# Decay sums in one fp32r pass for the first 64 tokens of a chunk, and fp32r part products for expert pairs 26 to 29

### What is the reference?

```python
def _L0_attn_ref(x, ...):                 # state-space part, 4 heads
    ...
    log_dA = A * dt_
    cum = jnp.cumsum(log_dA, axis=2)
    ...
    ldm = cum[:, :, :, None, :] - cum[:, :, None, :, :]
    decay = jnp.exp(jnp.where(causal, ldm, -jnp.inf))
    scores = jnp.einsum('bcign,bcjgn->bcijg', C_, B_) * SSD_SCALE
    scores = jnp.repeat(scores, rep, axis=-1) * decay
    ...
def _L0_ffn_ref(x, ...):                  # 64 experts of width 64, top 8 of each token
    ...
    h = jax.nn.silu(jnp.einsum('td,edf->etf', xf, W_up))
    y = jnp.einsum('etf,efd->etd', h, W_down)
    routed = jnp.einsum('etd,te->td', y, cw)
    return (shared + routed).reshape(B, S, D)
...
x = x + s * silu(ffn(xn))
```

### What does the change do?

Decay sums. The first 64 tokens of a chunk only sum over the first 64 partitions, so the high parts of these go on partitions 0 to 63 and the low parts on partitions 64 to 127 of one operand (`da_pair`, `spread_pair`, `later_pair`). The two passes of 512 columns become three of 256 (4 heads by 64 tokens): one with both parts for the first 64 tokens, two for the last 64. GpSimd's two products of 512 per chunk become three of 256, VectorE gets two more small operations per sequence, and ScalarE four small ones at the start.

Down products. For pairs 26 to 29 ScalarE copies the weighted hidden values to a high part and GpSimd subtracts it to give a low part (3 buffers of each), and the one fp32 matmul becomes the three fp32r passes of `mm3`, with weights that GpSimd splits once at the start. A `prod` buffer of such a pair is free once its low part is made. The down weights are laid out in DRAM with the four split pairs last. No pair has its low part made by VectorE (`LOW_BY_VECTOR` is empty). Signals and lists of semaphores are left out below.

```diff
 RING = 3
-DEPTH = 7
+DEPTH, PARTS = 7, 3
+LOW_BY_VECTOR = []
+LOW_BY_POOL = [26, 27, 28, 29]
+SPLIT = sorted(LOW_BY_VECTOR + LOW_BY_POOL)
+HALF_P = P // 2
 BLOCKS = 4
...
         up_hi, up_lo = sb("up_hi", [P, NP + 1, P], F32R), sb("up_lo", [P, NP + 1, P], F32R)
+        NS = len(SPLIT)
+        ORDER = [p for p in range(1, NP + 1) if p not in SPLIT] + SPLIT
         dn = sb("dn", [P, NP, D])
+        dn_hi, dn_lo = sb("dn_hi", [P, NS, D], F32R), sb("dn_lo", [P, NS, D], F32R)
         ws_land = sb("ws_land", [P, D])
...
         later = sb("later", [P, P], F32R)
+        later_pair = sb("later_pair", [P, P], F32R)
+        upper_pair = sb("upper_pair", [P, HALF_P])
         minus_half = sb("minus_half", [P, J])
...
         da_hi, da_lo = sb("da_hi", [P, J, H], F32R), sb("da_lo", [P, J, H], F32R)
-        spread_hi, spread_lo = sb("spread_hi", [P, J, H, P], F32R), sb("spread_lo", [P, J, H, P], F32R)
+        da_pair = sb("da_pair", [P, J, H], F32R)
+        spread_pair = sb("spread_pair", [P, J, H, HALF_P], F32R)
+        spread_hi, spread_lo = sb("spread_hi", [P, J, H, HALF_P], F32R), sb("spread_lo", [P, J, H, HALF_P], F32R)
         cum = sb("cum", [P, 2 * J * H])
...
         prod = sb("prod", [P, DEPTH, T])
+        ph, pl = sb("ph", [P, PARTS, T], F32R), sb("pl", [P, PARTS, T], F32R)
         shared = sb("shared", [P, T], F32R)
...
         def after_use(eng, b, p):
-            if p >= DEPTH:
-                down_done.wait(eng, b, p - DEPTH)
+            q = p - DEPTH if p >= DEPTH else max(q for q in range(1, NQ) if (q - p) % DEPTH == 0)
+            b = b if p >= DEPTH else b - 1
+            if q in SPLIT:
+                wait_low(eng, b, q)
             else:
-                down_done.wait_previous(eng, b, max(q for q in range(NQ) if (q - p) % DEPTH == 0))
+                down_done.wait(eng, b, q)
+        def wait_low(eng, b, p):
+            if p in LOW_BY_POOL:
+                low_by_pool.wait(eng, b, LOW_BY_POOL.index(p))
+            else:
+                low_by_vector.wait(eng, b, LOW_BY_VECTOR.index(p))
+        def after_parts_use(eng, b, k):
+            if k >= PARTS:
+                down_done.wait(eng, b, SPLIT[k - PARTS])
+            else:
+                down_done.wait_previous(eng, b, SPLIT[max(m for m in range(NS) if (m - k) % PARTS == 0)])
+        def make_low(eng, b, p, done):
+            k = SPLIT.index(p)
+            high_ready.wait(eng, b, k)
+            after_parts_use(eng, b, k)
+            eng.tensor_tensor(pl[:, k % PARTS, :], prod[:, p % DEPTH, :], ph[:, k % PARTS, :].bitcast(F32),
+                              ALU.subtract).then_inc(done.sem, 1)
         def first(b):
...
                     da_step.wait(pool, b)
+                    if first(b) and j == 0:
+                        pool.wait_ge(s_halves, 1)
                     filled["between"].wait_previous(pool, b, j)
-                    for part, spread in ((da_hi, spread_hi), (da_lo, spread_lo)):
-                        pool.tensor_tensor(spread[:, j, :, :], upper[:, :].unsqueeze(1).to_broadcast([P, H, P]),
-                                           part[:, j, :].bitcast(F32).unsqueeze(2).to_broadcast([P, H, P]), ALU.mult)\
+                    for part, mask, spread in ((da_pair, upper_pair[:, :], spread_pair), (da_hi, upper[:, HALF_P:], spread_hi),
+                                               (da_lo, upper[:, HALF_P:], spread_lo)):
+                        pool.tensor_tensor(spread[:, j, :, :], mask.unsqueeze(1).to_broadcast([P, H, HALF_P]),
+                                           part[:, j, :].bitcast(F32).unsqueeze(2).to_broadcast([P, H, HALF_P]), ALU.mult)\
                             .then_inc(spread_ready.sem, 1)
...
                         add_residual(b - 1)
+                    if p - 3 in LOW_BY_POOL:
+                        make_low(pool, b, p - 3, low_by_pool)
                     mixer.advance(p)
...
             Mixer(enter(0)).advance(LAST)
+            for i in range(2):
+                pool.wait_ge(s_down[i], 16)
+            pool.tensor_scalar(dn_hi[:, :, :], dn[:, NP - NS:, :], 1.0, None, ALU.mult).then_inc(s_down_parts, 1)
+            pool.wait_ge(s_down_parts, 1)
+            pool.tensor_tensor(dn_lo[:, :, :], dn[:, NP - NS:, :], dn_hi[:, :, :].bitcast(F32), ALU.subtract)\
+                .then_inc(s_down_parts, 1)
             for b in range(NB - 1):
...
                     act.activation(shared[:, :], hid[:, :], ACT.Copy).then_inc(shared_high_ready.sem, 1)
+            def high(b, p):
+                k = SPLIT.index(p)
+                prod_ready.wait(act, b, p)
+                after_parts_use(act, b, k)
+                act.activation(ph[:, k % PARTS, :], prod[:, p % DEPTH, :], ACT.Copy).then_inc(high_ready.sem, 1)
...
                         activate(b, p)
+                    if p - 2 in SPLIT:
+                        high(b, p - 2)
                     if p == 1 and b:
...
             split_high(0, SPLITS[0][0], SPLITS[0][1])
+            for rows_of in (slice(0, HALF_P), slice(HALF_P, P)):
+                act.activation(later_pair[rows_of, :], upper[0:HALF_P, :], ACT.Copy, scale=-1.0, bias=1.0)
+                last = act.activation(upper_pair[rows_of, :], upper[0:HALF_P, 0:HALF_P], ACT.Copy)
+            last.then_inc(s_halves, 1)
             mixer.advance(WHEN["dt_exp"][0])
...
                     dve.tensor_tensor(da_lo[:, :, :], da[:, :, :], da_hi[:, :, :].bitcast(F32), ALU.subtract).then_inc(da_step.sem, 1)
+                    dve.tensor_copy(da_pair[0:HALF_P, :, :], da[0:HALF_P, :, :]).then_inc(da_step.sem, 1)
+                    dve.tensor_tensor(da_pair[HALF_P:P, :, :], da[0:HALF_P, :, :], da_hi[0:HALF_P, :, :].bitcast(F32),
+                                      ALU.subtract).then_inc(da_step.sem, 1)
                     dve.sem_inc(dt_step.sem, 1)
...
                         weigh(b, p)
+                    if p - 3 in LOW_BY_VECTOR:
+                        make_low(dve, b, p - 3, low_by_vector)
                     if p == 1 and b:
...
                     if first(b) and j == 0:
+                        pe.wait_ge(s_halves, 1)
                         pe.wait_ge(s_first_weights, BY_PE)
-                    spread_ready.wait(pe, b, 2 * j + 1)
-                    o = bank_of("between", j)[:, :]
-                    pe.matmul(o, later[:, :], spread_lo[:, j, :, :].rearrange("p h t -> p (h t)"), start=True, stop=False)
-                    pe.matmul(o, later[:, :], spread_hi[:, j, :, :].rearrange("p h t -> p (h t)"), start=False, stop=True)\
+                    spread_ready.wait(pe, b, 3 * j + 2)
+                    o = bank_of("between", j)[:, :].rearrange("p (h t) -> p h t", h=H)
+                    pe.matmul(o[:, :, 0:HALF_P], later_pair[:, :], spread_pair[:, j, :, :], start=True, stop=True)
+                    pe.matmul(o[:, :, HALF_P:], later[:, :], spread_lo[:, j, :, :], start=True, stop=False)
+                    pe.matmul(o[:, :, HALF_P:], later[:, :], spread_hi[:, j, :, :], start=False, stop=True)\
                         .then_inc(filled["between"].sem, 1)
...
                     return
-                k = p - 1
+                if p in SPLIT:
+                    k = SPLIT.index(p)
+                    wait_low(pe, b, p)
+                    if b == 0 and k == 0:
+                        pe.wait_ge(s_down_parts, 2)
+                    mm3(bank[Y_BANK][:, :], dn_hi[:, k, :], dn_lo[:, k, :], ph[:, k % PARTS, :], pl[:, k % PARTS, :],
+                        start=False, stop=False).then_inc(down_done.sem, 1)
+                    return
+                k = ORDER.index(p)
                 if b == 0 and k % HALF == 0:
...
     row = np.concatenate([a["L0_ffn_expert_biases"], a["L0_attn_dt_bias"], a["L0_attn_A_log"]])
+    order = [p for p in range(E // 2) if p + 1 not in SPLIT] + [p - 1 for p in SPLIT]
     arrays = {
...
         "w_up": a["L0_ffn_W_up"].reshape(2, E // 2, D, F).transpose(2, 1, 3, 0).reshape(D, E * F),
-        "w_down": a["L0_ffn_W_down"].reshape(2, E // 2, F, D).transpose(2, 0, 1, 3).reshape(2 * F, (E // 2) * D),
+        "w_down": a["L0_ffn_W_down"].reshape(2, E // 2, F, D)[:, order].transpose(2, 0, 1, 3).reshape(2 * F, (E // 2) * D),
         "ws_up": np.concatenate([a["L0_ffn_Ws_up"]] * 2, axis=1),
```

More of the change, by code:

```diff
@@ L245, in build @@
         s_setup = sem("setup_made")
+        s_down_parts = sem("down_weight_parts_made")
+        s_halves = sem("half_masks_made")
         s_pick = sem("pick_matrices_made")
@@ L261, in build @@
         dt_step, dt_exp = signal("dt_step_done", 8 + len(LN_ODD)), signal("dt_exp_ready", 1)
-        spread_ready = signal("spread_ready", 2 * J)
+        spread_ready = signal("spread_ready", 3 * J)
         cum_kept = signal("cum_kept", 1)
         grown_ready, decay_ready = signal("decay_from_start_ready", 1), signal("decay_ready", J)
-        da_step = signal("da_step_done", 3)
+        da_step = signal("da_step_done", 5)
```

(10 more changed lines are left out.)

### Where does the old version spend its time?

The page is one execution under the profiler, slowest core; times in us unless marked ns, Lnnn a source line. Parts: engine busy times, 40 slices in busy tenths (PEclk is TensorE's granted clock), DMA queues, the critical chain, the costliest instruction groups (busy, mean ns, idle before and its releaser), DMA issues.

```text
span 574.6 us, 8293 instructions
## 1 busy us (share of the span) xinstructions
PE 560.4 (98%) x2370; PEld 384.1 (67%) x2370; DVE 384.2 (67%) x937; ACT 304.2 (53%) x619; POOL 326.9 (57%) x402
## 2 busy tenths in 40 slices
PE   6979999999999999999999999999999999999996
PEld 5847766667566776667756677667766667566763
DVE  3998486774867658766677757676486765865543
ACT  3872465824566354752648337482465734475332
POOL 4368926387183852849535693547817386192950
PEclk9999999999999999999999999999999999999999
DMA  7454325442256422554233531543325532156320
GB/s 270 156 199 148 128 74 192 161 143 93 72 184 208 137 76 85 186 179 164 75 123 132 195 129 74 164 158 134 122 74 192 183 127 95 54 183 211 132 90 19
DMA packets 28893, 79.36 MB, mean 138 GB/s; under 512 B 3120, under 2 KB 9648, under 8 KB 28592
## 3 DMA queue, kind: packets, MB, share of 16 engines
q1 hardware_dynamic: 28128, 78.53, 38.8%
q10 hardware_dynamic: 720, 0.30, 0.2%
HBM read 75.67 MB, written 3.15 MB: 137 GB/s over the span
## 4 chain that ended last, share of the span: by engine, by line
PE 84%; ACT 6%; DVE 5%; issue 3%; POOL 1%; POOLq 0%; ACTq 0%; DVEq 0%
PE bank L1226 35%; PE bank L1059 11%; PE bank L1061 11%; PE bank L1060 11%; PE bank L1167 5%; DVE xc L904 3%; PE bank L1151 2%; PE bank L1178 2%; ACT xraw L658 1%; ACT L682 1%; PE bank L1135 1%; PE bank L1143 1%; PE bank L1130 1%; DVE prod L997 1%; ACT bank L718 1%
## 5 line engine op out<-in xcount | busy, mean ns | idle before, releaser
L1226 PE MATMUL bank<-prod,dn 128*128 128x512 f32 x512 | 246.7, 592 | 0.0
L997 DVE TENSOR_TENSOR prod<-bank,cwb 128x512 f32<-128x512 f32 x256 | 172.5, 683 | 88.8 <-ACT bank L718 80.8
L718 ACT ACTIVATE bank<-bank 128x512 f32<-128x512 f32 x264 | 146.7, 580 | 50.1 <-PE bank L1061 48.7
L1059 PE MATMUL bank<-xl,up_hi 128*128 128x512 f32 x264 | 147.4, 558 | 3.7 <-DVE prod L997 3.3
L1226 PEld LDWEIGHTS bank<-prod,dn 128*128 128x128 f32 x512 | 95.6, 189 | 56.1 <-issue 42.9
L1061 PE MATMUL bank<-xh,up_hi 128*128 128x512 f32 x264 | 104.1, 394 | 0.0
L1060 PE MATMUL bank<-xh,up_lo 128*128 128x512 f32 x264 | 103.7, 393 | 0.0
L510 POOL TENSOR_TENSOR spread_hi<-upper,da_hi 128x512 fp32r<-128x512 f32 x32 | 34.7, 1085 | 93.2 <-DVE da_lo L846 93.2
L521 POOL TENSOR_TENSOR mix<-decay,smask 128x512 f32<-128x512 f32 x32 | 42.2, 1318 | 71.0 <-DVE smask L927 70.8
L1059 PEld LDWEIGHTS bank<-xl,up_hi 128*128 128x128 f32 x264 | 49.9, 189 | 31.9 <-issue 16.1
L1060 PEld LDWEIGHTS bank<-xh,up_lo 128*128 128x128 f32 x264 | 50.1, 190 | 22.9 <-issue 20.1
(11 more groups left out here) (147 smaller groups left out, 797.0 us busy)
## 6 DMA issues: line engine op xcount, KB each, us to landing
cwb<-cw_rows SPq DMA_DIRECT2D x127, 512.0 KB, 4.2
x_tok<-x SPq DMA_DIRECT2D x8, 256.0 KB, 2.9
dn<-w_down SPq DMA_DIRECT2D x2, 1024.0 KB, 11.5
x_res<-x_t SPq DMA_DIRECT2D x8, 256.0 KB, 2.6
out<-S SPq DMA_DIRECT2D x8, 256.0 KB, 4.4
landing<-w_up SPq DMA_DIRECT2D x3, 512.0 KB, 8.1
cw_rows<-cws SPq DMA_DIRECT2D x16, 64.0 KB, 2.1
prod<-w_up SPq DMA_DIRECT2D x1, 512.0 KB, 6.2
```

The costliest lines, as they stand in the source:

```text
L718: act.activation(hid[:, :], hid[:, :], ACT.Silu).then_inc(u_read.sem, 1)
L997: dve.tensor_tensor(prod[:, p % DEPTH, :], u_bank(b, p)[:, :], cwb[:, i % BLOCKS, k % 2, :], ALU.mult)\
L1059: pe.matmul(out_, lhs_hi, rhs_lo, start=start, stop=False)
L1226: pe.matmul(bank[Y_BANK][:, :], dn[:, k, :], prod[:, p % DEPTH, :], start=False, stop=(p == NP))\
```

### How fast was the old version?

| | before |
|---|---|
| median of 3 executions | 576.22 us (576.13 to 577.62) |
| profiled execution: time, span | 576.34 us, 574.6 us |
| TensorE matmuls busy | 560.4 us (98% of the span) |
| TensorE weight loads busy (under the matmuls) | 384.1 us (67%) |
| VectorE / ScalarE / GpSimd busy | 384.2 (67%) / 304.2 (53%) / 326.9 us (57%) |
| granted TensorE clock | 9 in every slice (90% or more of full speed) |
| share of the chain that ended last | TensorE 84%, ScalarE 6%, VectorE 5%, issue 3%, GpSimd 1% |

### Faster or slower?

The kernel now needs 0.95% more time.

The changed kernel takes 582.45 us (median of 4 executions, 582.41 to 582.46), beside 576.92 us for the kernel before (4 executions, 576.13 to 577.92): a ratio of 1.0095, 95% interval 1.0075 to 1.0115. It is slower by 0.95%. The profiled execution spans 580.7 us, 6.1 us more than before.

What follows compares the result with a forecast made beforehand. The prediction took TensorE to bound the kernel and summed 576.2 - 5.0 (down products) - 2.9 (decay sums) + 2.4 (new waits) + 1.3 (start) = 572.0 us, with a range of 567.5 to 575.5 us.

Steps and rivals of the forecast that it cites:

- TensorE bounds the kernel, so what leaves its list counts nearly in full, unless a new wait eats it: Whole kernel: TensorE's matmuls are busy for 98% of the span, so work taken off it counts nearly in full.
- A split down product saves 0.155 us, 5.0 us in all: Down products: three fp32r passes at about 0.70 us replace one at about 0.86 us, for 32 products: 5.0 us gained.
- The decay sums save 0.09 us a chunk, 2.9 us in all: Decay sums: two passes of 0.235 us become three of 0.125 us, in each of 32 chunks: 2.9 us gained.
- 0.3 us of waiting a sequence, 2.4 us in all: Split down products: allowance for new waits, as pair 29's low part waits for a buffer, ScalarE and GpSimd: 2.4 us lost.
- 1.3 us more at the start: Kernel start: TensorE waits for a chain of four small ScalarE and two VectorE operations: 1.3 us lost.
- The strongest way to the other side: ScalarE's copies delay SiLUs, TensorE waits 1.3 us a sequence, decay sums gain nothing: 583.6 us; slower by over 0.3%: chance 0.08.

### Why the kernel became slower though the work on TensorE fell

The main cause, by experiment: GpSimd's new subtractions read two operands from SBUF, and while the first of them ran, VectorE's product of sigmoid and mask (a step of the routing), which also reads two from SBUF, did not finish. It took 1.45 us instead of 0.42 in each of seven sequences, and TensorE reached the transposes of the routing weights 1.05 us later: 7.4 us in all, more than the measured loss of 6.1 us between the profiled executions (574.6 and 580.7 us). One spare subtraction put at that place into the kernel before, with nothing else changed, held the product for 0.72 us and made each sequence 0.72 us longer (583.5 us, beside 578.0 for the kernel before); a fill of a spare buffer there, which reads nothing, cost nothing (577.9 us). The changed kernel with those subtractions cut to one column, which leaves the low part of the hidden values out of the four down products, and with ScalarE's copies, the waits and TensorE's passes kept, took 568.6 us, with the product back at 0.42 us.

The Trainium skill says this on its page "SBUF — State Buffer", section "Who interferes with whom": a VectorE instruction with two SBUF inputs contends with a GpSimd instruction that reads SBUF, not with one that only writes it, and the later one is blocked for the whole instruction. The traces agree: 1.45 us against 0.42 under the subtraction that had started 0.10 us earlier, 1.14 us under the spare one that had started 0.41 us earlier, 0.42 us under the fill, and 0.42 us for the sum (TENSOR_REDUCE), with a single input, that ran under the second subtraction. The held product ended 0.28 us after the subtraction in both cases.

Point by point:

- "TensorE bounds the kernel, so what leaves its list counts nearly in full, unless a new wait eats it." New waits did eat it: TensorE's matmuls fell by 5.3 us of busy time and its idle time grew by 11.4 us.
- "A split down product saves 0.155 us, 5.0 us in all." The price was right. With the subtractions cut to one column, the stretch that holds the four split products got 0.66 us shorter; the forecast says 0.62. In the changed kernel almost none of it is left (12.97 us, 13.00 before), because the first pass of pair 29 waits for its low part and starts 0.80 us after the pass before it instead of 0.23: 0.57 us.
- "The decay sums save 0.09 us a chunk, 2.9 us in all." Near: alone they made each later sequence 0.45 us shorter, 3.2 us in seven. In the whole change this is lost again: TensorE waits 0.5 us before the fourth chunk for ScalarE's exponentials.
- "0.3 us of waiting a sequence, 2.4 us in all." This is the step that failed. It stood for the new waits of the split products. It counted the wait for the low parts (0.57 us, for 0.3, with a subtraction of 1.28 us and not 1.04) and took GpSimd for free at that place, because it sat idle for 11.10 us there. Idle means that GpSimd had nothing to do, not that VectorE could spare what GpSimd's reads take away. The hold-up of VectorE's product, for which the sum had nothing, costs 1.05 us a sequence, and the wait for the exponentials 0.5 us.
- Those 0.5 us: the time steps' first operation took 1.09 us instead of 0.17, ending with the subtraction of pair 29. By the traces, GpSimd's mask products for the decay sums, then its sum of the residual, then VectorE's taps under that sum, and then ScalarE's exponentials come later for it: these start 6.71 us after the shared down product, 6.18 us with the decay sums alone. That chain is read from the traces; no run took this one hold-up away by itself. With all the subtractions cut to one column, that operation was back at 0.16 us and the wait fell from 0.5 to 0.16 us.
- "1.3 us more at the start." Wrong in sign. The small operations cost 0.1 us there in the profile of the changed kernel (the cumulative sums start at 27.1 us, 27.0 before); with the decay sums alone and with the subtractions cut to one column, which have the same small operations, they start at 27.4 and 27.5 us, and why is not shown. The first sequence gained 1.9 us. VectorE's three taps beside GpSimd's mask products took 3.04 us instead of 4.49, since those products are shorter now and each holds up a tap for less time; TensorE's wait there fell from 3.10 to 1.53 us. The same contention stood in the kernel before and was not read there.
- The strongest way to the other side, 583.6 us, lies near the measured 582.45, but by luck: it had TensorE wait 1.3 us a sequence because ScalarE's copies delay its SiLUs, and the decay sums gain nothing. With all the copies kept and the subtractions cut the kernel took 568.6 us. Its trace has 1.5 us more waiting of TensorE in all than that of the decay sums alone, which has no copies; the copies cost no more than that.

The sum as measured, by the spans: 574.6 us, less 1.9 in the first sequence, plus 7 x 1.15, gives 580.7 us. The 1.15 are +1.05 before the routing weights' transposes, nothing in the stretch of the split products, and +0.1 from there on, where the decay sums' own gain and the wait for the exponentials nearly cancel.

Waiting does not cure it. With pair 26's subtraction made to wait for the product, the product was back at 0.42 us, the next product of two SBUF operands took 1.25 us instead of 0.42, TensorE waited 0.97 us for it, and the kernel took 582.7 us.

### What carries over to other kernels?

Before GpSimd is given work at a place where it is idle, read which VectorE instructions run there, and count those with two SBUF inputs as held for up to the whole GpSimd instruction if that one reads SBUF too; operands in PSUM are safe by these traces (the weighted values, 0.68 us beside the subtractions). The signs stood in the profile before: GpSimd's mask products at 1.04 us alone and 1.49 beside VectorE's taps, and one product of VectorE (`S<-S,gate_t`) at 1.08 to 1.10 us beside the mask products, and 0.69 us in the last sequence, where GpSimd was idle. An engine off the critical path is worth moving work to only if it does not touch what the critical one's suppliers use. To price such a hold-up, put one spare operation of the same kind and size at that place, at the moment the real one would start: 0.41 us earlier or 0.10 us earlier than the product made the difference between 0.72 and 1.03 us.

### What did the runs show of the hardware?

The hold-up isn't only for two inputs. The time steps' first operation has one SBUF input of 128 x 16 values and an SBUF output, and took 1.09 us instead of 0.17 while a subtraction ran (`TENSOR_SCALAR dtr<-dtu`). The Trainium skill, page "SBUF — State Buffer", section "Who interferes with whom", lists tensor_scalar among the operations that can take the shared ports in a 2-port mode; the 1.09 us agree.

TensorE's clock can fall in or right after the wait of the first sequence. The profile of the kernel before has 3.10 us of TensorE waiting from about 30 us on, and a granted clock of 1.00 afterwards. The split products alone have the same wait (3.06 us) and this (busy time of TensorE's matmuls, its weight loads, VectorE, ScalarE and GpSimd, then granted clock, DMA share, GB/s):

```profile
33.00:39.00 6.00, 5.79 (x10) 3.22 (x11) 5.96 (x9) 1.23 (x4) 5.83 (x5) 0.50 0.41 140
```

the kernel before with the fill, with a wait of 3.06 us too:

```profile
33.00:39.00 6.00, 5.85 (x15) 3.53 (x16) 5.96 (x9) 1.80 (x4) 5.49 (x5) 0.72 0.40 140
```

and the changed kernel, whose wait is 1.53 us:

```profile
33.00:39.00 6.00, 6.00 (x24) 3.73 (x22) 3.99 (x6) 4.45 (x8) 5.83 (x5) 1.00 0.63 219
```

A granted clock of 0.50 is the level of 1.2 GHz: TensorE has 10 matmul records in these 6 us, where the changed kernel has 24. It costs 2.8 us in the first sequence of the kernel with the spare subtraction (first transposes at 45.4 us, 42.56 before), and 1.6 us with the fill (44.16 us), whose whole span is 1.6 us longer than that of the profile before. The Trainium skill, page "TensorE: Matmul & The Clock Gate", section "What's actually happening", describes a gate that lets TensorE run at half rate after idling. The traces with 0.50 and 0.72 agree; the kernel before, with a wait as long, kept 1.00 in its profiled execution.

This makes most of the spread of the kernel before, from 576.39 to 580.77 us. Beside the experiments it ran 20 times, and the mean granted clock of each execution sorts the spans: 574.7 to 574.9 us at 1.00, 575.9 to 576.3 at 0.995 to 0.997, 577.4 and 577.5 at 0.992. Of the 38 executions of this kernel and the three others with a wait of 3.1 us, 31 have 0.997 or less; the 16 of the four kernels with a wait of 1.5 us all have 0.998 or more. So a shorter wait at the start can save more than the wait itself. What decides whether the clock falls in a single execution is not shown.
